# A multiplication with the identity ahead of each item's product in both gather layers

## The diff under test

Before the product of each item, after the wait for its one-hot and for its bank, TensorE multiplies the one-hot with the 128x128 identity into the first 128 columns of the item's bank. Then it waits for the gathered rows and does the product as before, which starts the bank afresh (`start=True`) and overwrites those columns. The wait for the bank, which stood behind the wait for the rows, now stands ahead of it.

```diff
             else:
                 m.wait_ge(hots_in, i // HOTS + 1)
                 hot = hot1[:, i % (2 * HOTS), :]
-            m.wait_ge(ring_in[i % RING], 16 * (ring_loads(l, i % RING) + i // RING + 1))
             if i >= nbank:
                 m.wait_ge(added, l * ITEMS + i - nbank + 1)
+            m.matmul(bank[i % nbank][:, 0:P], lhsT=hot, rhs=ident[:, :], start=True, stop=True)
+            m.wait_ge(ring_in[i % RING], 16 * (ring_loads(l, i % RING) + i // RING + 1))
             m.matmul(bank[i % nbank][:, 0:width], lhsT=hot,
                      rhs=ring[:, i % RING, 0:width], start=True, stop=True).then_inc(sum_made, 1)
             beside(i)
```

## The program it belongs to

```python
# graph layer 0
feat_src = (features @ W_src).reshape(n, HEADS, HEAD_DIM)
msgs = feat_src[src]
sums = jax.ops.segment_sum(msgs, dst, num_segments=n)
...
# graph layer 1
xw = h6_all @ W
msgs = xw[col_sl] * norm[:, None]
h7 = jax.ops.segment_sum(msgs, row_sl, num_segments=N) + b
h = jax.nn.relu(h7 @ W1 + b1)
out = h @ W2 + b2
```

## The kernel as it stood

| what | before |
|---|---|
| time, median of 3 runs | 3,803.58 us (3,800.67 to 3,807.81) |
| the profiled execution's own time | 3,807.95 us |
| its span | 3,806.2 us |
| TensorE products, busy share of the span | 76% |
| VectorE | 63% |
| GpSimd | 59% |
| ScalarE | 35% |
| mean granted TensorE clock | 0.873 of full |
| product of line 802, layer 0 | 1,660 records, 536.8 us busy |
| product of line 802, layer 1 | 1,660 records, 625.0 us busy |

### One profiled run, no edit

How to read it: one execution, slowest core, us unless ns; L and a number is a source line. 1 busy time by engine, 2 the same in 40 slices (tenths; PEclk the granted TensorE clock), 3 DMA queues, 4 the chain that set the end, 5 groups by cost and what they waited for, 6 DMA issues and landing times.

```text
span 3806.2 us, 50070 instructions
## 1 busy us (share of the span) xinstructions
PE 2878.5 (76%) x13577; PEld 2095.2 (55%) x13577; DVE 2396.8 (63%) x6175; ACT 1326.0 (35%) x3355; POOL 2233.4 (59%) x2178
## 2 busy tenths in 40 slices
PE   7767767777777769996996666666666666689999
PEld 6434444666666655555875344344444434479998
DVE  6676777777777776655665555555555555554443
ACT  6334555666666554441111011111110011134554
POOL 3766666666666744403555666666666666536666
PEclk9888888999999989998998777888787777789999
DMA  6332233333333335534554343333333333523443
GB/s 192 93 90 81 85 89 92 89 89 88 89 89 88 93 87 171 156 135 129 170 180 140 103 117 113 113 113 111 113 117 113 111 111 114 89 56 61 68 68 60
DMA packets 209866, 405.73 MB, mean 107 GB/s; under 512 B 48293, under 2 KB 131838, under 8 KB 209328
## 3 DMA queue, kind: packets, MB, share of 16 engines
q0 software_dynamic: 124624, 303.07, 30.7%
q1 hardware_dynamic: 83136, 97.49, 7.8%
q10 hardware_dynamic: 1824, 1.84, 0.2%
HBM read 316.98 MB, written 88.96 MB: 107 GB/s over the span
## 4 chain that ended last, share of the span: by engine, by line
PE 52%; DVE 15%; issue 13%; another core or an unknown queue 11%; ACT 6%; DVEq 1%; POOL 1%; DMA 1%; ACTq 0%; POOLq 0%
PE bank L802 15%; PE bank L2297 5%; PE bank L1886 5%; PE bank L2306 5%; DVE acc_or_weights L762 5%; PE bank L1598 4%; PE bank L1361 4%; PE bank L1135 3%; PE bank L1056 3%; PE bank L2048 2%; ACT normed L1042 2%; ACT acc_or_weights L1118 1%; PE bank L2079 1%; ACT acc_or_weights L1123 1%
## 5 line engine op out<-in xcount | busy, mean ns | idle before, releaser
L816 POOL DMA_INDIRECT ring_or_weights<-gather_table,item_other_node x830 | 860.2, 1036 | 414.4 <-issue 218.2
L762 DVE TENSOR_TENSOR acc_or_weights<-bank,acc_or_weights 128x257 f32 (+1 forms) x1660 | 700.4, 422 | 614.2 <-PE bank L802 292.1
L816 POOL DMA_INDIRECT ring_or_weights<-scaled_and_whole_rows,item_other_node x830 | 789.5, 951 | 468.0 <-issue 229.6
L802 PE MATMUL bank<-ring_or_weights 128*128 128x256 f32 x1660 | 625.0, 497 | 413.1 <-DVE acc_or_weights L762 204.8
L802 PEld LDWEIGHTS bank<-ring_or_weights 128*128 128x128 f32 x1660 | 336.4, 236 | 657.4 <-issue 615.6
L802 PE MATMUL bank<-ring_or_weights,normed 128*128 128x257 f32 x1660 | 536.8, 431 | 127.3 <-DVE acc_or_weights L762 59.9
L802 PEld LDWEIGHTS bank<-ring_or_weights,normed 128*128 128x128 f32 x1660 | 317.9, 213 | 236.4 <-issue 186.3
L1135 PE MATMUL bank<-acc_or_weights,normed 128*98 128x256 f32 x782 | 277.9, 440 | 204.4 <-ACT acc_or_weights L1123 142.6
L2040 ACT ACTIVATE normed<-bank,bias_columns 128x256 f32<-128x256 f32 (+1 forms) x50 | 20.8, 466 | 806.4 <-PE bank L2048 526.6
L1042 ACT ACTIVATE normed<-normed,edge_records_by_src 128x64 f32<-128x64 f32 x784 | 209.1, 341 | 254.6 <-DVE normed L1017 191.2
L1135 PEld LDWEIGHTS bank<-acc_or_weights,normed 128*98 128x98 f32 x782 | 123.3, 181 | 313.6 <-ACT acc_or_weights L1123 204.1
(11 more groups left out here) (362 smaller groups left out, 4501.8 us busy)
## 6 DMA issues: line engine op xcount, KB each, us to landing
hidden_rows<-normed SPq DMA_DIRECT2D x49, 512.0 KB
ring_or_weights<-gather_table,item_other_node POOLq DMA_INDIRECT x830
ring_or_weights<-scaled_and_whole_rows,item_other_node POOLq DMA_INDIRECT x830
acc_or_weights<-in_L_ffn_Wd SPq DMA_DIRECT2D x8, 1024.0 KB
acc_or_weights<-in_L_ffn_W SPq DMA_DIRECT2D x16, 512.0 KB
hidden_rows<-x_rows SPq DMA_DIRECT2D x7, 896.0 KB
gather_table<-normed SPq DMA_DIRECT2D x24, 258.0 KB
normed<-scaled_and_whole_rows SPq DMA_DIRECT2D x24, 256.0 KB
```

Of the source, the lines that this page charges most:

```text
L762: v.tensor_tensor(into, bank[i % nbank][:, 0:width], into, ALU.add).then_inc(added, 1)
L802: m.matmul(bank[i % nbank][:, 0:width], lhsT=hot, rhs=ring[:, i % RING, 0:width], start=True, stop=True).then_inc(sum_made, 1)
L816: g.indirect_dma_start(ring[:, i % RING, 0:D], None, table, IndirectOffsetOnAxis(ap=gidx[:, i:i + 1], axis=0)).then_inc(ring_in[i % RING], 16)
```

## On the chip

Slower: a run takes 1.0% more time than it did.

| what | before | changed |
|---|---|---|
| median of 10 runs each | 3,805.69 us (3,789.97 to 3,818.29) | 3,842.05 us (3,826.48 to 3,863.19) |
| the profiled execution's own time | 3,807.95 us | 3,846.96 us |
| its span | 3,806.2 us | 3,845.2 us |
| TensorE busy | 76% | 81% |
| mean granted clock | 0.873 | 0.911 |

The ratio is 1.0102, 95% interval 1.0072 to 1.0132: about 39 us slower. Both profiled executions lie near their medians, so their difference, 39 us, can be followed through the stages.

The account below looks back on a forecast made before the run. GpSimd was taken to set most of the pace in both gather layers, TensorE mattering where behind. 3,804 us plus 25 us from 600 to 1,360 us, the other two stretches together unchanged, gave 3,829 us, range 3,765 to 3,890.

Parts of the forecast that it names:

- GpSimd sets the pace, TensorE counts where it is behind: Both gather layers: 830 items need at least about 1,060 us on GpSimd; its wait for unread ring slots is 347 us.
- The addition is mostly not hidden, since the bank and not the rows ends the wait: Before the real product: 265 us of TensorE idle put to the bank, 8 us to layer 0's rows, which alone hide work.
- The price of one product, 0.26 us at full clock: Each added 128-column fp32 identity product on TensorE costs about 0.26 us at full clock, about twice that at half clock.
- The clock pays for the addition in layer 0's first half and in layer 1, no change there: 88 to 600 us and layer 1: higher clock roughly repays; layer 1 at 0.92 has about 930 of 1,259 us busy.
- A fifth of the addition in layer 0's second half reaches the end, 25 us: 600 to 1,360 us, clock nearly full: some 490 items add about 125 us, a fifth reaching the end, plus 25 us.

## Afterwards

### Why the prediction was right in direction and size and wrong about the place

**The cause of the outcome.** In layer 1 the added product with the identity stands between the wait for a free bank and the item's real product, and two banks take turns. Everything behind it comes later: the product, VectorE's add, the head steps in TensorE's queue, and the release of the ring slots for which GpSimd waits. GpSimd's idle time in layer 1 grew from 468 to 506 us and the layer from 1,258 to 1,294 us, nearly all of the 39 us by which the kernel became slower. With the product in layer 1 alone the kernel took 3,838 us against 3,802 before, as much as with both layers. With the same product issued ahead of the wait for the bank it took 3,820 us; without it, and with the waits in their new order, 3,796 us. So half of the cost or more (18 of 36 us by the medians, 27 of 39 by the ratios) is its place behind the bank's wait. The rest remained in the one other place that was tried; how it splits between later head steps and later products was not taken apart.

Counted item by item in the two traces, one turn of a bank in layer 1, from TensorE's start on an item to its start on the item two later, takes 3.03 us on average before and 3.12 us in the changed kernel. The identity product put 0.31 us into the turn. The real product became 0.11 us shorter, the time from its end to its add 0.07 us and the time from the end of the add to TensorE's next start 0.04 us. What is left, 0.09 us for every two items, is 36 us over 830 items.

**GpSimd sets the pace, TensorE counts where it is behind: held.** The gathers cost 789 us in layer 1 in every kernel here within 4 us, and only the idle time between them moved. But GpSimd's own part, gathers and the idle time named "issue", is 1,019 of the layer's 1,258 us. The loop of product and add over two banks set part of the pace too: a third bank alone made the kernel 23 us faster.

**The addition is mostly not hidden, since the bank and not the rows ends the wait: held, but not for the reason read.** The forecast took it from the 265 us that the profile puts to the bank and the 8 us that it puts to the rows. Another 242 us stood under "issue", which the forecast left out. Those names follow the order of the wait instructions: with no identity product and the rows' wait last, the bank's share over both layers fell from 265 us to 3.5 us, while the idle time in layer 1 stayed at 403 us in place of 413. What shows it is the changed kernel: 340 us of idle time ahead of the identity product in layer 1, 0.0 us between it and the real product, and 324 of the 340 us end just after the add that frees the bank. In layer 0 the rows were late by 2.5 us in all.

**The price of one product, 0.26 us at full clock: about right.** From its start to the start of the real product 0.22 us passed at the high clock, and 0.31 us on average over layer 1. Of that, 36 us over 830 items, 0.04 us per item, reached the end: a fifth of the price at the high clock.

**The clock pays for the addition in layer 0's first half and in layer 1, no change there: failed, and this is the step that missed.** The forecast raised layer 1's clock from 0.78 to 0.92 and compared busy sums, 930 of 1,259 us. The busy sum came out near (913.5 us), but by two errors that cancelled: the clock rose to 0.85 only, at which the forecast's 858 us of full-clock work would have been 1,009 us. And the comparison was the wrong one: TensorE had idle time in layer 1 before and after, yet the layer grew by 36 us, because what counts is how late each product ends. A real product became shorter by the clock, 625.0 to 583.1 us busy over the layer, 42 us; the product put before it was busy for 404.7 us. The Trainium skill, page "TensorE: Matmul & The Clock Gate", section "A second HAM failure mode: psum-queue depth-cycling", says of another kernel, one of bf16 products 512 columns wide, that short idle gaps between groups of products that cycle through PSUM banks make the clock switch to and fro. The idle gaps and the 0.78 of layer 1 fit it; but with three banks in place of two the clock was 0.78 again, so the number of banks did not set it here.

**A fifth of the addition in layer 0's second half reaches the end, 25 us: failed.** All of layer 0 took 1,272 us before and 1,280 us after, and seven kernels without a product there, the one before among them, took 1,258 to 1,295 us. So no cost is measured, and with the product in layer 1 alone the kernel was as slow as with both. TensorE had room in another wait. Ahead of the degree sums' product it idles for ScalarE's one-hots; TensorE's waits of layer 0 before:

```profile
PE bank L1135 <- ACT acc_or_weights L1123: 142.6, 120, 4.2
...
PE bank L1135 <- issue: 50.5, 48, 3.0
PE bank L1135 <- DVE acc_or_weights L762: 10.7, 10, 3.0
```

and in the changed kernel:

```profile
PE bank L1136 <- ACT acc_or_weights L1124: 79.3, 82, 4.9
...
PE bank L1136 <- issue: 26.3, 39, 1.6
PE bank L1136 <- DVE acc_or_weights L762: 5.5, 7, 2.2
```

That is 204 us before and 111 us changed; with the product in layer 1 alone it is 207 us. So this wait shrank by 93 us only where layer 0 had the added product: a part of the addition filled it. Layer 0 also has four banks in place of two; how much of its tolerance is due to them was not tried.

**Together.** Two misses cancelled: 25 us were forecast in layer 0 and came out as about none, none were forecast in layer 1 and came out as 36 us. The time, 3,842 us against 3,829 forecast, was near the forecast by luck, with a wrong sum.

### What to carry to other kernels

Work added "while an engine waits" can be hidden only if it stands ahead of the wait that ends last; even there it cost 18 us here, half of what it cost behind that wait. Look at where the idle time lies afterwards: if it still stands ahead of the added work and none stands behind it, the work is in series with what it was meant to overlap. Compare what a higher clock takes off the products (42 us of busy time here) with what the addition puts before them (405 us) for a queue in which others wait for each product, and not the busy sums with the span.

### What the runs showed of the hardware

- The granted clock of layer 1 rose with added work in steps that became smaller: 0.78 without, 0.85 with one identity product per item, 0.90 with two, while the time rose by 36 and 106 us.
- The high and low durations of a record in these rows fit two clock levels, 1.2 and 2.4 GHz: the real product of layer 1 has a minimum of 377 ns and a maximum of 793 ns in the kernel before.
- A third bank for layer 1's items, without any added work, took 23 us off the kernel (ratio 0.9931, 0.9904 to 0.9958) at the same granted clock, 0.78.
- A result can be released well after the profile's modelled end of its product. Before 136 of layer 1's 830 adds VectorE sat idle until a signal of TensorE that came more than 0.2 us after that end, 240 us together; in the changed kernel it was 207 adds and 336 us. The cause of the delay is not shown.
